# Two layer norms moved from VectorE to ScalarE, and the rotated queries given another bank, in a pipelined two-layer attention and expert kernel

## The diff under test

The norms of stages C and D were applied by VectorE as (x - mean) * rstd. Now VectorE computes a small shift, -mean * rstd, and ScalarE applies rstd * x + shift in four 128x128 pieces. The third hidden chunk goes ahead of them on ScalarE, and on TensorE the third up product goes ahead of the C transposes and the second down product ahead of the D transposes. The rotated query product writes to bank 7 instead of bank 0, so it no longer waits for the reader of the plain query product, and it stands ahead of the first down product. GpSimd's sum of tokens and output bias goes behind the copies of the rows of stage D.

```diff
-LOGITS0_BANK, OHT_BANK = 5, 7
+LOGITS0_BANK, OHT_BANK, QROT_BANK = 5, 7, 7
...
 # GpSimd, step
-                if c is not None:
-                    pool.wait_ge(sem["x_ready1"], NJ * c)
-                    nc.gpsimd.tensor_tensor(xcb[:], xc[:], spread(A1["bo1"], 1, NJ), ALU.add).then_inc(
-                        sem["xcb_ready"], 1)
                 if a is not None:
                     pool.wait_ge(sem["qsin_ready"], a + 1)
...
+                if c is not None:
+                    pool.wait_ge(sem["x_ready1"], NJ * c)
+                    nc.gpsimd.tensor_tensor(xcb[:], xc[:], spread(A1["bo1"], 1, NJ), ALU.add).then_inc(
+                        sem["xcb_ready"], 1)
...
 # ScalarE
+            def norm_apply(s, i, name, dst, x):
+                act.wait_ge(sem[f"norm_shift_{name}"], i + 1)
+                for j in range(NJ):
+                    last = nc.scalar.activation(dst[:, j], x[:, j], ACT.Identity, bias=s["shift"][:, j:j + 1],
+                                                scale=s["rstd"][:, j:j + 1])
+                last.then_inc(sem[f"xn_ready_{name}"], 1)
...
                 hidden(0)
                 hidden(1)
+                hidden(2)
                 if CC:
+                    norm_apply(SC, c, "C", xn_c, xc)
                     evacuate(SC["xt"][:], bank[5][:], "xt_psum_C", c + 1, "xt_ready_C")
                 spare(8)
-                hidden(2)
                 if DD:
+                    norm_apply(SD, d, "D", xn_d, xd[:, d % 2])
                     evacuate(SD["xt"][:], bank[1][:], "xt_psum_D", d + 1, "xt_ready_D")
...
 # VectorE
+            def norm_shift(s, i, name):
+                dve.wait_ge(sem[f"rstd_ready_{name}"], i + 1)
+                nc.vector.scalar_tensor_tensor(s["shift"][:], s["mv"][:, :, 0], -1.0, s["rstd"][:], ALU.mult, ALU.mult
+                                               ).then_inc(sem[f"norm_shift_{name}"], 1)
...
                 if CC:
-                    norm_apply(SC, c, "C", xn_c, xc)
+                    norm_shift(SC, c, "C")
                 if A:
                     dve.wait_ge(sem["q0_psum"], 2 * a + 2)
-                    tt(qsin[:], bank[0][:], C["sinq"], ALU.mult).then_inc(sem["qsin_ready"], 1)
+                    tt(qsin[:], bank[QROT_BANK][:], C["sinq"], ALU.mult).then_inc(sem["qsin_ready"], 1)
                 if DD:
-                    norm_apply(SD, d, "D", xn_d, xd[:, d % 2])
+                    norm_shift(SD, d, "D")
...
 # TensorE
             def prepare_values1():
                 pe.wait_ge(sem["ctx_rep_ready"], 1)
+                pe.wait_ge(sem["qsin_ready"], 1)
...
+                    if tile_bank[j] == QROT_BANK and A:
+                        pe.wait_ge(sem["qsin_ready"], a + 1)
...
                 up0(0)
                 up0(1)
-                down0(0)
-                if A:
-                    pe.wait_ge(sem["qcos_ready"], a + 1)
-                    mm(bank[0][:], w0s[:, P:2 * P], SA["xt"][:]).then_inc(sem["q0_psum"], 1)
+                if A:
+                    mm(bank[QROT_BANK][:], w0s[:, P:2 * P], SA["xt"][:]).then_inc(sem["q0_psum"], 1)
                     if first:
                         prepare_layer1()
+                down0(0)
+                up0(2)
                 spare(1)
                 if CC:
                     pe.wait_ge(sem["xn_ready_C"], c + 1)
                     transposes(bank[5], flat(xn_c[:]), NJ, "xt_psum_C")
-                up0(2)
+                down0(1)
                 spare(8, 9)
                 if DD:
                     pe.wait_ge(sem["xn_ready_D"], d + 1)
                     transposes(bank[1], flat(xn_d[:]), NJ, "xt_psum_D")
-                down0(1)
                 if CC:
                     pe.wait_ge(sem["xt_ready_C"], c + 1)
                     mm(bank[6][:], A1["q1"], SC["xt"][:]).then_inc(sem["q1_psum"], 1)
```

More of the change, by code:

```diff
@@ L158, in stage @@
             return dict(st=sb(f"st_{s}", [P, NJ, 6]), mv=sb(f"mv_{s}", [P, NJ, 2]), var=sb(f"var_{s}", [P, NJ]),
-                        rstd=sb(f"rstd_{s}", [P, NJ]), xt=sb(f"xt_{s}", [P, SEQ]))
+                        rstd=sb(f"rstd_{s}", [P, NJ]), shift=sb(f"shift_{s}", [P, NJ]), xt=sb(f"xt_{s}", [P, SEQ]))
         SA, SB, SC, SD = (stage(s) for s in "ABCD")
```

## The program it belongs to

```python
def _layernorm(x, axis=-1, eps=1e-05):
    m = jnp.mean(x, axis=axis, keepdims=True)
    v = jnp.var(x, axis=axis, keepdims=True)
    return (x - m) / jnp.sqrt(v + eps)

# A: 4 heads, rotary queries and keys, one key/value head, mask
x = x + _L0_xattn_ref(_layernorm(x), ctx_1024, mask_BxS2_bk0, ...)
# B: 32 experts of 32 hidden units, the best one of each token
x = x + _L0_ffn_ref(_layernorm(x), ...)
# C: 16 heads, biases
x = x + _L1_xattn_ref(_layernorm(x), ctx_1024, ctx_1024, ...)
# D: 8 experts of 512 hidden units, the best one of each token
x = x + _L1_ffn_ref(_layernorm(x), ...)
```

## The kernel as it stood

| | |
|---|---|
| time, median of 3 (lowest to highest) | 268.24 us (268.0 to 272.09) |
| the profiled execution's own time, and its span | 271.22 us, 269.4 us |
| TensorE (PE) busy | 228.4 us, 85% |
| VectorE (DVE) busy | 172.3 us, 64% |
| ScalarE (ACT) busy | 107.0 us, 40% |
| GpSimd (POOL) busy | 88.9 us, 33% |
| chain that ended last | PE 54%, DVE 30%, ACT 5%, POOL 3% |
| mean granted TensorE clock | 0.963 |

### Its profile

How to read it: one execution, slowest core, us unless ns; L and a number is a source line. 1 busy time by engine, 2 the same in 40 slices (tenths; PEclk the granted TensorE clock), 3 DMA queues, 4 the chain that set the end, 5 groups by cost and what they waited for, 6 DMA issues and landing times.

```text
span 269.4 us, 4554 instructions
## 1 busy us (share of the span) xinstructions
PE 228.4 (85%) x1428; PEld 149.0 (55%) x1428; DVE 172.3 (64%) x560; ACT 107.0 (40%) x194; POOL 88.9 (33%) x103
## 2 busy tenths in 40 slices
PE   7677979988999996898976998778989699999970
PEld 2254434445355562554542544356779598899960
DVE  4689661367566799378769268793988575445440
ACT  1101023322444522424513335335466256677730
POOL 4029111111401114301254105044164566444441
PEclk9869999997999999999999999999999979999995
DMA  6995999999999800000020002244020013233200
GB/s 209 347 418 237 295 276 278 303 290 287 277 291 283 235 16 0 0 2 0 0 81 1 0 0 81 59 109 124 24 84 20 15 50 112 61 89 82 75 15 0
DMA packets 26743, 34.53 MB, mean 128 GB/s; under 512 B 1857, under 2 KB 24517, under 8 KB 26466
## 3 DMA queue, kind: packets, MB, share of 16 engines
q1 hardware_dynamic: 24274, 25.55, 35.2%
q10 hardware_dynamic: 720, 5.55, 5.3%
q0 software_dynamic: 1728, 3.16, 3.5%
HBM read 12.01 MB, written 23.15 MB: 131 GB/s over the span
## 4 chain that ended last, share of the span: by engine, by line
PE 54%; DVE 30%; ACT 5%; issue 3%; POOL 3%; DMA 2%; SPq 0%; ACTq 0%; DVEq 0%; POOLq 0%
PE bank L870 48%; PE bank L880 5%; DMA pk<-pack 2%; DVE sh L527 2%; DVE xn_d L623 2%; DVE max L530 2%; DVE inv L701 2%; DVE xn_b L623 2%; DVE xn_a L623 2%; DVE xn_c L623 1%; DVE st_B L612 1%; DVE st_D L612 1%; DVE x_b L527 1%; DVE st_C L612 1%; ACT ht L400 1%
## 5 line engine op out<-in xcount | busy, mean ns | idle before, releaser
L328 POOL DMA_INDIRECT out<-x_a x30 | 29.4, 980 | 37.2 <-DVE x_a L634 35.6
L870 PE MATMUL bank<-ht,w 128*128 128x512 f32 x64 | 33.5, 606 | 2.5 <-ACT ht L400 2.5
L870 PE MATMUL bank<-xt_b,w 128*128 128x512 f32 x64 | 33.5, 607 | 0.0
L530 DVE TENSOR_REDUCE max<-bank 128x16 f32<-128x512 f32 x20 | 13.6, 682 | 21.4 <-PE bank L870 21.3
L400 ACT ACTIVATE ht<-bank,pk 128x512 f32<-128x512 f32 x32 | 21.4, 682 | 13.5 <-PE bank L870 13.5
L441 ACT ACTIVATE ex<-sh 128x512 f32<-128x512 f32 x16 | 10.1, 630 | 29.1 <-DVE sh L527 29.1
L380 POOL DMA_INDIRECT sorted_tokens<-row,pos x16 | 15.7, 981 | 16.3 <-DVE pos L648 11.8
L701 DVE RECIPROCAL inv<-bank 128x128 f32<-128x128 f32 x16 | 15.2, 951 | 2.4 <-PE bank L870 2.4
L870 PEld LDWEIGHTS bank<-ht,w 128*128 128x128 f32 x64 | 10.5, 190 | 10.7 <-issue 8.0
L400 ACT ACTIVATE pt<-bank 128x512 f32<-128x512 f32 x20 | 11.6, 588 | 12.1 <-PE bank L880 12.1
L527 DVE TENSOR_TENSOR x_a<-slot_in,bank 128x128 f32<-128x128 f32 x30 | 8.6, 286 | 12.0 <-PE bank L870 12.0
(11 more groups left out here) (206 smaller groups left out, 504.0 us busy)
## 6 DMA issues: line engine op xcount, KB each, us to landing
sorted_tokens<-empty_row SPq DMA_DIRECT2D x16, 1156.5 KB, 15.9
slot_in<-sorted_tokens SPq DMA_DIRECT2D x30, 128.5 KB, 2.0
fc<-fc_in ACTq DMA_DIRECT2D x1, 2048.0 KB, 10.5
proj<-proj_in ACTq DMA_DIRECT2D x1, 2048.0 KB, 15.2
w<-w_in ACTq DMA_DIRECT2D x2, 512.0 KB, 5.7
x_a<-x_in SPq DMA_DIRECT2D x1, 768.0 KB, 8.7
cst<-consts SPq DMA_DIRECT2D x1, 695.0 KB, 7.6
pk<-pack SPq DMA_DIRECT2D x1, 577.0 KB, 6.4
```

The source lines that it names most:

```text
L328: nc.gpsimd.indirect_dma_start(out=out_rows, out_offset=bass.IndirectOffsetOnAxis(ap=down[:, r, D:].bitcast(U32), axis=0), in_=down[:, r, ...
L530: return nc.vector.tensor_reduce(dst, src, AX_X, op)
L870: return nc.tensor.matmul(dst, lhsT, rhs, start=start, stop=stop)
```

## Forecast, written ahead of the run

The prediction took TensorE, busy for 85% of the span, to set the pace. It summed -1.4 us (first two steps) and +3.0 us (later steps) to +1.6 us, 269.8 us, with a range of 266.0 to 272.4 us.

## Timing with the edit

Slower: a run takes 3.5% more time than it did.

The changed kernel takes 279.39 us (median of four, 277.77 to 282.72) beside 269.25 us for the kernel before (268.0 to 272.09): 1.0347 times as long, with a 95% interval of 1.0278 to 1.0416. That is some 9 us more. The longest execution of the changed kernel, 282.72 us, was in a slower state, and the ratio compares the fast ones alone. The profiled executions differ by less, 275.8 against 269.4 us of span, because the one of the changed kernel was its shortest, while the one of the kernel before was longer than its median.

The account below looks back on a forecast made before the run.

Parts of the forecast that it names:

- The price of a norm on ScalarE: Norms of stages C and D on ScalarE: four 128x128 pieces at about 0.27 us each, 1.1 us a norm.
- the sum: Over all steps: -1.4 us in the first two, +3.0 us from the third on, together +1.6 us.
- The queue on ScalarE: From the third step, norms stand behind the third hidden chunk on ScalarE: 0.68 + 1.1 + 0.6 + 1.1 us in series.
- The walk: Each step followed to TensorE's first product after the transposes: +1.0, -0.7, +1.1, +1.4, +0.2 us, third step to last.
- The won bank: Rotated query product in its own bank fills TensorE's 0.65 us wait; about 0.7 us won in each of the first two steps.
- VectorE's freed time buys nothing: After the change, time freed on VectorE gains nothing, since TensorE sets the pace after it.
- 4.3 us that faster norms could win: TensorE's stalls where the change acts: 2.0 us second attention's tokens, 1.5 us second router's, 0.8 us query product's reader.
- case for a faster kernel: Advanced chunks hide ScalarE's series; 4.3 us of stalls and 1.4 us go: 262.6 us; chance 0.06 for over 2% faster.

## Afterwards

### Why the prediction was wrong

The main cause: the norms of stages C and D take 1.63 us each on ScalarE, in one queue with the hidden chunk and the copies that TensorE also needs, and TensorE waits for them 11.1 us (7.2 + 3.9) where it waited 3.5 us for VectorE's. With both norms back on VectorE and everything else of the change kept, the kernel took 265.54 us, 0.9775 of the time before (0.9734 to 0.9816); with them the changed kernel takes 1.0347 of it. The norms on ScalarE alone, in the old order, made it 1.0425.

- **The price of a norm on ScalarE: missed, and the largest step that failed.** The forecast took four times the 0.27 us of a plain 128x128 copy, 1.1 us. The trace has 481 ns for a piece and 1.63 us for four. The copy has fixed factors; the norm reads both a scale and a shift for each partition. The Trainium skill, "ScalarE: Activation LUTs", section "What ACT_TABLE_LOAD costs", puts an activation with immediate scale and bias at 186 ns + 0.833 ns per element, each per-partition pointer operand at 93 ns more, and the overlap of neighbours at 93 ns. An estimate by that page is 186 + 107 + 2 x 93 = 479 ns a piece and 4 x 479 - 3 x 93 = 1.64 us a norm; this trace agrees, with 481 ns and 1.63 us. With one 128x512 instruction of 0.80 us for a norm, at the same place, the kernel took 0.9987 of the time before (0.9891 to 1.0083), no slower than before; that is less than the 1.1 us of the forecast, a price that no run had.
- **The clock: no term in the sum, the second step that failed.** The longer waits let the granted clock fall to 0.50 for over 6 us of the fifth step and over 3 us of the fourth, where the kernel before had 1.00, and pairs of 128x512 products took 1.74 to 1.92 us instead of 1.02. With products of zeros in the waits the clock there stayed at 1.00 and the kernel took 1.0155 of the time before instead of 1.0347, with the norms as late as ever. The Trainium skill, "TensorE: Matmul & The Clock Gate", section "What's actually happening", says that the throttled clock is the default and that activity releases it; the run with zeros agrees, at 0.50 without them and 1.00 with them.
- **The queue on ScalarE: right, at the price that it was given.** The forecast had the third hidden chunk, the C norm, the copy and the D norm in series, and walked each step forward. The table has what each step took beyond the kernel before, in us, counted between the same copies of ScalarE in one profiled execution of each kernel; the two columns in the middle, and the kernel before, held the clock at 1.00 in these steps.

  | step | forecast | norm of 0.80 us | norm of 1.63 us, waits filled | changed kernel |
  |---|---|---|---|---|
  | third | +1.0 | +0.75 | +1.57 | +1.57 |
  | fourth | -0.7 | -1.55 | +0.12 | +0.63 |
  | fifth | +1.1 | +0.49 | +2.14 | +4.42 |
  | sixth, and into the last | +1.6 | +0.81 | +2.89 | +2.98 |
  | sum | +3.0 | +0.5 | +6.7 | +9.6 |

  In proportion between the two middle columns, a norm of 1.1 us would give +1.0, -0.9, +1.1 and +1.6 us, an estimate from these runs. The walk fits it; the price takes the sum to +6.7, and the clock to +9.6 us. With the C norm ahead of the chunk, the copy of the C transposes came 0.9 to 2.4 us sooner and the kernel took 1.0126 of the time before.
- **The won bank: right in the second step, missed in the first.** The forecast gave the rotated queries 0.7 us in each of the first two steps, from a wait of 0.65 us for the first hidden chunk that it had read in the fourth; the first step has no hidden chunk. From the first copy of stage A's transposes to the first copy of stage B's, with the clock at 1.00 throughout, it took 20.97 us with the norms on ScalarE and the old bank and 20.98 us in the changed kernel: the bank won nothing there. TensorE's wait of 0.9 us for the reader of the plain queries went, and its wait for GpSimd's sum of the two query products grew (1.5 us with the old bank, 2.6 us with the new). From the second copy of A's transposes to the second of B's it took 23.19 us before and 22.37 us after, again at 1.00: 0.8 us won, by the bank and the new order of products together. The 2.35 us by which the profiled first step ended sooner are 0.86 us of earlier loads (first copy of transposes at 10.17 instead of 11.03 us) and the lower clock that the profiled execution of the kernel before had there.
- **"VectorE's freed time buys nothing": not contradicted.** VectorE lost 12 us of work and the kernel became slower; what the freed time was worth by itself was not tried. The forecast's 4.3 us that faster norms could win held 0.8 us that were not a norm's but the query bank's, and its case for a faster kernel comes to 262.5 us (268.24 - 4.3 - 1.4), not 262.6.
- **What the forecast did not see is the worth of the rest.** With the norms left on VectorE, the reordering, the bank and GpSimd's later sum gain 2.25% (1.84 to 2.66%), about 6 us, of which the third to sixth steps hold 4.9 us. The change as made gave that away and 9 us more. With the norms on ScalarE the same parts moved the time only from 1.0425 to 1.0347 of the time before, and these intervals overlap. How the 6 us divide among the three parts was not tried.

### What to carry to other kernels

Before work is moved from a busy engine to an idle one, look up a row of the same form, with the same kinds of operands, and ask who waits for its result: ScalarE, idle for 60% of the span, was no help where its in-order queue stood between TensorE and its next product. A wait on TensorE costs more than its length where the clock falls behind it, as in the fifth step here, which was 2.3 us shorter with the same waits filled by useless products. And a change of several parts is tried part by part: the parts that were kept together with the norms were worth 2.25% without them.

### What was not expected of the hardware

- One of VectorE's four 128x128 norm pieces in the kernel before took up to 1215 ns (C) and 1290 ns (D), where the shortest took 331 ns. In the fourth step the four C pieces took 1.98 us while GpSimd's sum of tokens and bias ran (1.09 us from 106.10 us), and the four D pieces 2.06 us beside its sum of queries (1.30 us from 108.21 us); in the fifth step, with only GpSimd's 128x4 power beside them, four C pieces took 1.11 us. With that sum of tokens put later and the norms on VectorE, no C piece took over 349 ns, while D pieces still reached 1286 ns beside the sum of queries. The Trainium skill, "SBUF — State Buffer", section "Who interferes with whom", has VectorE's wide modes and GpSimd share a pair of ports that one of them holds for a whole instruction; one long piece beside each GpSimd instruction, instead of four slowed ones, agrees with it.
- Cutting 6.6 us of ScalarE's time gave back some 10 us by the ratios. In the third to sixth steps of the profiled executions it was 9.1 us. Filling TensorE's waits with useless products gave back 2.9 us of these by the clock, though the norms came no sooner; the other 6.2 us lie between two kernels that both held the clock at 1.00 there, with norms of 1.63 and 0.80 us.
